# A mixture of experts without a combine stage: gated rows added to the result by accumulating scatters

**Profiler page.** The page is one execution under the profiler, slowest core; times in us unless marked ns, Lnnn a source line. Parts: engine busy times, 40 slices in busy tenths (PEclk is TensorE's granted clock), DMA queues, the critical chain, the costliest instruction groups (busy, mean ns, idle before and its releaser), DMA issues. The chain is left out here.

```text
span 3431.5 us, 50942 instructions
## 1 busy us (share of the span) xinstructions
PE 3270.4 (95%) x16755; PEld 2732.3 (80%) x16755; DVE 1935.2 (56%) x4244; ACT 1018.5 (30%) x1812; POOL 986.8 (29%) x894
## 2 busy tenths in 40 slices
PE   8878689999999999999999999997999999999898
PEld 6767568888888888888888888885888888888777
DVE  6862155555546455555546455545777766776432
ACT  3562333323232333323233333322222222222111
POOL 3910022222222222222222222224334442333120
PEclk9998889999999999999999999998999999999986
DMA  4459512111121211111121211103211222111498
GB/s 122 145 168 244 158 55 51 25 34 42 25 51 25 51 25 49 27 31 45 25 51 25 51 25 39 37 14 95 81 55 49 79 77 85 54 50 54 112 280 243
DMA packets 242493, 253.55 MB, mean 74 GB/s; under 512 B 82018, under 2 KB 207924, under 8 KB 240356
## 3 DMA queue, kind: packets, MB, share of 16 engines
q1 hardware_dynamic: 224374, 243.67, 25.6%
q10 hardware_dynamic: 17950, 8.46, 0.9%
q0 software_dynamic: 80, 0.26, 0.0%
HBM read 146.18 MB, written 106.17 MB: 74 GB/s over the span
## 5 line engine op out<-in xcount | busy, mean ns | idle before, releaser
L86 PE MATMUL ps_m<-a_hi,w_hi 128*128 128x504 f32 x2048 | 807.0, 394 | 20.9 <-DVE w_lo L840 20.9
L88 PE MATMUL ps_m<-a_hi,w_lo 128*128 128x504 f32 x2048 | 796.2, 389 | 0.0
L87 PE MATMUL ps_m<-a_lo,w_hi 128*128 128x504 f32 x2048 | 795.7, 389 | 0.0
L981 ACT ACTIVATE relu<-ps_m,rb 128x504 f32<-128x504 f32 x512 | 349.0, 682 | 1221.6 <-PE ps_m L88 1221.6
L950 POOL CAST a_part<-a_rest 128x504 bf16<-128x504 f32 x256 | 182.4, 712 | 1391.1 <-DVE a_rest L1104 1391.1
L86 PEld LDWEIGHTS ps_m<-a_hi,w_hi 128*128 128x128 f32 x2048 | 385.4, 188 | 99.4 <-DVE w_lo L840 21.3
L88 PEld LDWEIGHTS ps_m<-a_hi,w_lo 128*128 128x128 f32 x2048 | 384.9, 188 | 80.4
L87 PEld LDWEIGHTS ps_m<-a_lo,w_hi 128*128 128x128 f32 x2048 | 385.7, 188 | 75.3
L1101 DVE CAST a_part<-relu 128x504 bf16<-128x504 f32 x256 | 108.3, 423 | 597.9 <-ACT relu L981 597.9
L1608 PE MATMUL ps_o<-d_w,d_a_hi 128*128 128x512 f32 x1216 | 429.0, 397 | 0.0
L1522 ACT ACTIVATE d_relu<-ps_d,d_b 128x512 f32<-128x512 f32 (+1 forms) x320 | 213.9, 668 | 617.6 <-PE ps_d L88 498.9
(11 more groups left out here) (245 smaller groups left out, 4733.9 us busy)
## 6 DMA issues: line engine op xcount, KB each, us to landing
rows_scratch<-rows SPq DMA_DIRECT2D x32, 608.0 KB, 7.9
slots_scratch<-d_out SPq DMA_DIRECT2D x152, 128.0 KB, 1.7
d_rows<-rows_scratch SPq DMA_DIRECT2D x7, 2432.0 KB, 8.8
w_raw<-in_L_ffn_eW SPq DMA_DIRECT2D x16, 1024.0 KB, 8.2
e_slots<-slots_scratch SPq DMA_DIRECT2D x64, 256.0 KB
h_scratch<-xn SPq DMA_DIRECT2D x64, 252.0 KB
rows_in<-kern_scratch SPq DMA_DIRECT2D x32, 504.0 KB
c_h<-h_scratch SPq DMA_DIRECT2D x32, 504.0 KB
```

The source lines that it names most:

```text
L86: pe.matmul(out, w_hi, x_hi, start=start, stop=False)
L87: pe.matmul(out, w_hi, x_lo, start=False, stop=False)
L88: return pe.matmul(out, w_lo, x_hi, start=False, stop=stop)
L981: act.activation(relu[:, t % RELU], ps_m[t % MM][:, 0:GT], ACT.Relu, bias=bias[:, t:t + 1]).then_inc(relu_done, 1)
```

**Starting point.**

| what | us |
|---|---|
| time, median of 3 runs | 3435.32 (3433.64 to 3446.95) |
| the profiled execution's own time | 3433.46 |
| its span | 3431.5 |
| PE busy | 3270.4 (95%) |
| DVE busy | 1935.2 (56%) |
| ACT busy | 1018.5 (30%) |
| POOL busy | 986.8 (29%) |

**Reference program.**

```python
B, T, C, E, k = 128, 125+1, 256, 8, 2           # T: the token stage adds one step
capacity = int(T / E * 1.25)                    # 19
def _L0_ffn_ref(x, ...):
    h = relu(x @ rW1 + rb1)                     # 256 -> 1024
    h = relu(h @ rW2 + rb2)                     # 1024 -> 1024
    scales = softmax(h @ rW3 + rb3)             # 8 experts
    topk_scales, topk_experts = top_k(scales, k)
    e_flat = topk_experts.reshape(B, T * k)
    onehot = one_hot(e_flat, E)
    pos_excl = cumsum(onehot, axis=1) - onehot  # place in the expert's queue, per batch row
    pos = take_along_axis(pos_excl, e_flat)
    keep = pos < capacity
    dispatched[e, b, pos] = x where keep        # (E, B, 19, C)
    hh = relu(einsum('ebnc,ech->ebnh', dispatched, eW1) + eb1)
    eout = einsum('ebnh,ehc->ebnc', hh, eW2) + eb2
    gathered = eout[e_flat, b, pos] where keep
    return sum(topk_scales * gathered, over k)
h = tokens(x)                                   # conv of 32 taps, two projections
h = h + states(layernorm(h))                    # long convolution along time
h = h + _L0_ffn_ref(layernorm(h))               # h before the sum is called h2 below
```

**Change tried.** The combine stage goes, and with it the stored slots and the stored h2. The router stores h2 straight into the result. Beside the rows it gathers, by the same one-hot matrices, one metadata row per slot: the token's number, and the gate in three bf16 parts for each expert. Places are given to the tokens that did not choose an expert too, after the chosen ones, so that every one of the 19 slots of a batch row and expert names another token; an unchosen one has gate 0. In the experts stage the metadata of an expert is loaded and turned into row indices and gates; ScalarE scales each slot's 128 rows by the gate, and GpSimd adds them to the result by an indirect DMA with accumulation (152 of them, 128 rows of 1 KB each), two tiles behind. GpSimd waits at each expert's start until the scatters of the expert before have landed. The buffer of rows is doubled, and the split of the weights is put in two parts.

```diff
--- before.py
+++ after.py
...
                 wait(sp, h2_ready, g + 1)
-                sp.dma_start(h2_dram[:, bass.ds(g * GB, GB), :], h2[:]).then_inc(h2_stored, 16)
+                sp.dma_start(result[bass.ds(g * GB, GB)].rearrange("b t c -> t b c"), h2[:]).then_inc(h2_stored, 16)
...
+                wait(sp, meta_copied, g + 1)
+                sp.dma_start(meta_dram[bass.ds(g * P, P), :], meta[:]).then_inc(meta_stored, 16)
             def store_left(n):
                 sp.dma_start(y_dram[:, LEFT[n], P:C], y_left[:, LEFT[n], P:C]).then_inc(left_stored[n], 16)
...
                     act.copy(rows[:, n // GB, :, n % GB, :], bank_of(n).rearrange("p (e s) -> p e s", e=E))\
                        .then_inc(rows_copied, 1)
+                wait(act, meta_stored, 16 * g)
+                act.copy(meta[:], meta_ps).then_inc(meta_copied, 1)
...
+                ch.step(dve.tensor_scalar(unchosen[:], chosen[:].rearrange("p b e -> p (b e)"), -1.0, 1.0, ALU.mult, ALU.add))
...
             def slots(g):
-                at = place[:, bass.ds(g * GB * E, GB * E)]
-                wait(dve, pos_done, g + 1)
-                dve.tensor_scalar(key[:], chosen[:], -1000.0, 1000.0, ALU.mult, ALU.add).then_inc(route_chain, 1)
+                wait(dve, pos_done, 2 * (g + 1))
+                dve.scalar_tensor_tensor(place[:], turn_ps, w["token"][0:T, 0:1], unchosen[:], ALU.add, ALU.mult)\
+                   .then_inc(route_chain, 1)
                 dve.wait_ge(route_chain, (g + 1) * ROUTE_STEPS)
-                dve.tensor_tensor(at, pos_ps, key[:].rearrange("p b e -> p (b e)"), ALU.add)\
-                   .then_inc(place_ready, 1)
+                dve.tensor_tensor(place[:], pos_ps, place[:], ALU.add).then_inc(place_ready, 1)
...
+            def meta_of(g):
+                ch = Chain(dve, meta_chain, g * META_STEPS)
+                part = [meta_w[:, :, 1 + n * E:1 + (n + 1) * E] for n in range(3)]
+                ch.step(dve.tensor_tensor(gate[:], prob[:], chosen[:], ALU.mult))
+                ch.step(dve.tensor_copy(part[0], gate[:]))
+                ch.step(dve.tensor_tensor(gate_rest[:], gate[:], part[0], ALU.subtract))
+                ch.step(dve.tensor_copy(part[1], gate_rest[:]))
+                dve.tensor_tensor(part[2], gate_rest[:], part[1], ALU.subtract).then_inc(meta_w_ready, 1)
...
                 pe.matmul(pos_ps, w["earlier"][:], chosen_bf[:], start=True, stop=True).then_inc(pos_done, 1)
+                pe.matmul(turn_ps, w["balance"][:], chosen_bf[:], start=True, stop=True).then_inc(pos_done, 1)
...
+                        pe.matmul(bank_of(n), x2_part[part][:, b, c * P:(c + 1) * P], hot, start=(part == 0),
+                                  stop=(part == 2))
+                wait(pe, meta_w_ready, g + 1)
+                for b in range(GB):
+                    hot = onehot[:, b * E:(b + 1) * E, :].rearrange("p e s -> p (e s)")
+                    last = pe.matmul(meta_ps[32 * b:32 * (b + 1)], meta_w[:, b, :], hot, start=True, stop=True)
                 last.then_inc(rows_done, 1)
...
+    rows_dram, meta_dram = scratch["rows"], scratch["meta"]
+    result_rows = result.rearrange("b t c -> (b t) c")
+    by_batch = meta_dram.rearrange("(b r) s -> b r s", b=B)
...
-            def store(e, j):
-                for r in range(slots_of(j)):
-                    wait(sp, out_ready, e * CAP + j * SPT + r + 1)
-                    sp.dma_start(out_dram[bass.ds(e * CAP + j * SPT + r, 1)].rearrange("o b c -> b (o c)"), out[:, r])\
-                      .then_inc(out_stored[r], 16)
+            def load_meta(e, q):
+                wait(sp, meta_ready, e - 1)
+                sp.dma_start(meta_in[q][:, 0, :], by_batch[:, 0, bass.ds(e * CAP, CAP)]).then_inc(meta_loaded[q], 16)
+                sp.dma_start(meta_in[q][:, 1:4, :], gates[:, :, bass.ds(e, 1), :].rearrange("b n o s -> b (n o) s"))\
+                  .then_inc(meta_loaded[q], 16)
             sp.dma_start(b1_rows[:], A["L0_ffn_eb1"].rearrange("e (k p) -> (e k) p", p=P)).then_inc(b1_in, 16)
...
+            for s in range(2):
+                for r in range(SPT):
+                    sp.wait_ge(out_added[s][r], 16 * added_before(E // 2, 0, 0, s, r))
...
+            def scatter(i, q, j):
+                e, n = 2 * i + q, (q * TPE + j) % 2
+                if j == 0:
+                    wait_apart(pool, meta_ready, e + 1, passed_pool)
+                    for s in range(2):
+                        for r in range(SPT):
+                            wait_apart(pool, out_added[s][r], 16 * added_before(i, q, 0, s, r), passed_pool)
+                    pool.sem_inc(scattered, 1)
+                for r in range(slots_of(j)):
+                    at = j * SPT + r
+                    wait_apart(pool, scaled, e * CAP + at + 1, passed_pool)
+                    pool.indirect_dma_start(result_rows, bass.IndirectOffsetOnAxis(ap=row_at[q][:, at:at + 1], axis=0),
+                                            out[n][:, r], None, bounds_check=B * T - 1, compute_op=ALU.add)\
+                        .then_inc(out_added[n][r], 16)
             def split_x(e, j, q):
                 n = slots_of(j)
...
                     for j in range(TPE):
                         if not (first and q == 0 and j == 0):
                             split_x(2 * i + q, j, q)
+                        if j == 1 and not (last and q == 1):
+                            split_w1(2 * i + q + 1, 1 - q)
                         if j == 2 and not (last and q == 1):
-                            split_w(2 * i + q + 1, 1 - q)
+                            split_w2(2 * i + q + 1, 1 - q)
+                        if not (first and q == 0 and j < 2):
+                            scatter(*two_before(i, q, j))
             in_turns(pool, turn)
+            scatter(E // 2 - 1, 1, TPE - 2)
+            scatter(E // 2 - 1, 1, TPE - 1)
         @block.scalar
         def _(act):
...
+            def scale(i, q, j):
+                e, n = 2 * i + q, (q * TPE + j) % 2
+                if j == 0:
+                    wait_apart(act, meta_ready, e + 1, passed_act)
+                for r in range(slots_of(j)):
+                    at = j * SPT + r
+                    wait_apart(act, out_ready, e * CAP + at + 1, passed_act)
+                    act.activation(out[n][:, r], out[n][:, r], ACT.Copy, scale=gate[q][:, at:at + 1]).then_inc(scaled, 1)
...
+                                scale(*two_before(i, q, j))
             in_turns(act, turn)
+            scale(E // 2 - 1, 1, TPE - 2)
+            scale(E // 2 - 1, 1, TPE - 1)
...
+            def meta_of(i, q):
+                e = 2 * i + q
+                wait(dve, meta_loaded[q], 32 * (i + 1))
+                wait_apart(dve, scattered, e, passed_dve)
+                ch = Chain(dve, meta_steps, 2 * e)
+                ch.step(dve.tensor_scalar(row_at[q][:], meta_in[q][:, 0], w["first_row"][:, 0:1], None, ALU.add))
+                ch.step(dve.tensor_tensor(gate[q][:], meta_in[q][:, 1], meta_in[q][:, 2], ALU.add))
+                dve.tensor_tensor(gate[q][:], gate[q][:], meta_in[q][:, 3], ALU.add).then_inc(meta_ready, 1)
+            def add_bias(i, q, j):
...
-                    wait(dve, out_done, e * CAP + j * SPT + r + 1)
-                    wait(dve, out_stored[r], 16 * (e * (TPE if r < slots_of(TPE - 1) else TPE - 1) + j))
-                    dve.tensor_tensor(out[:, r], ps_o[r][:, C:2 * C], b2[:, q], ALU.add).then_inc(low_added, 1)
-                    wait(dve, low_added, e * CAP + j * SPT + r + 1)
-                    dve.tensor_tensor(out[:, r], ps_o[r][:, 0:C], out[:, r], ALU.add).then_inc(out_ready, 1)
+                    at = e * CAP + j * SPT + r + 1
+                    wait(dve, out_done, at)
+                    wait_apart(dve, out_added[s][r], 16 * added_before(i, q, j, s, r), passed_dve)
+                    dve.tensor_tensor(out[s][:, r], ps_o[r][:, C:2 * C], b2[:, q], ALU.add).then_inc(low_added, 1)
+                    wait(dve, low_added, at)
+                    dve.tensor_tensor(out[s][:, r], ps_o[r][:, 0:C], out[s][:, r], ALU.add).then_inc(out_ready, 1)
             def turn(i, first=False, last=False):
                 for q in range(2):
...
+                        if j == 0:
+                            meta_of(i, q)
                         if not (first and q == 0 and j == 0):
-                            add_bias(*before(e, j), q if j else 1 - q)
+                            add_bias(*one_before(i, q, j))
...
-def phase_combine(nc, scratch, w, place, gate, result):
...
-        phase_router(nc, A, scratch, w, raw, xn, place, gate, d)
-        phase_experts(nc, A, scratch, w, d)
-        phase_combine(nc, scratch, w, place, gate, result)
+        phase_router(nc, A, scratch, w, raw, xn, result, d)
+        phase_experts(nc, A, scratch, w, d, result)
...
```

(124 more changed lines are left out.)

153 lines of the change are left out of this document (7 added, 146 removed).

**Effect.** Change in run time: -5.6%.

The changed kernel took 3244.34 us (median of 4 runs, 3242.92 to 3245.54) against 3436.61 us before (4 runs, 3433.64 to 3446.95). The ratio is 0.9442, with a 95% interval of 0.9418 to 0.9465: 5.6% faster. The profiled execution took 3242.92 us, its span 3241.1.

The account below looks back on a forecast made before the run. It took TensorE to bound the kernel up to the experts' last store, with the combine stage standing alone after it. The terms summed as 3435 - 209 + 18 + 6 = 3250 us, range 3228 to 3330.

Parts of the forecast that it names:

- The 209 us are wholly on the path: Combine stage at the end, after the experts' last store: all its 209 us set the end and go.
- 18 us for the router's new matmuls: Router, on TensorE: 160 small matmuls in 32 groups, 36 us at most, estimated at half for overlap, add 18 us.
- 6 us for the tail: End of the kernel: the last three scalings, scatters and their landing replace the store and add 6 us.
- A scatter costs GpSimd 1 to 2 us: Experts, GpSimd's queue: no row prices an indirect scatter, so 1 to 2 us each was guessed.
- The experts stay as they are: Experts: GpSimd, busy 39 of 101 us per expert, has 62 us for 19 scatters, 3.3 us each; nothing added.
- The way to a slower kernel: Experts: 5 us scatters need 134 us of GpSimd per expert, delaying x splits; 264 us more, about 3514 us; slower 0.05.

**Why the prediction was right, and where a step of it failed.**

**The main cause of the measured outcome is that the combine stage was a block of 209 us alone at the end of the path, and it is gone.** The prediction read this from two rows: the last store of an expert's row at 3220.2 us and the first load of the stage at 3222.4, of a span of 3431.5. With that stage alone left out of the kernel before, the time fell by 203 us (196 to 210), and the stage in front of it kept its length within 2.2 us. The windows view of the combine stage, before, shows what the prediction says of it, that TensorE is slow there and the DMA engines are full (granted clock 0.77, DMA share 0.90):

```profile
3222.40:3431.50 209.10, 185.59 (x768) 151.95 (x768) 68.83 (x96) 33.69 (x64) 41.93 (x32) 0.77 0.90 254
```

The change as a whole gave 192 us (3436.61 to 3244.34). The trace puts what it gives back at 18.7 us: 11.2 up to the experts, 2.5 in them, 5.0 behind them.

The prediction was 3250 us against 3244.34. It counted 24 us to come back where the trace has 18.7, and nearly all of the difference is the router's term. Its terms, one by one:

- **The 209 us are wholly on the path.** Held, as above.
- **18 us for the router's new matmuls, half of their mean durations.** The mechanism was right, the size was off: up to the experts the change costs 11.2 us. (The whole of the mean durations is 35.2 us by the rows that the prediction used, not 36.) Five such matmuls per group, added to the kernel before and read by nobody, made the router 11.4 us longer, the changed kernel 11.5. A row's mean of 240 ns is the time from start to modelled end; the distance at which they pass is 71 ns, less than a third of it.
- **6 us for the tail, where the last scalings, scatters and their landing replace a store.** 5.0 measured. The last scatter starts at 3235.1, and the span ends 6.0 us later; in the median a scatter lands 3.9 us after its issue.
- **A scatter costs GpSimd 1 to 2 us, a guess.** The guess held: 1.65 us in the median, with 0.30 us before the next.
- **The experts stay as they are, because GpSimd has 62 us per expert free, 3.3 us for each scatter.** That nothing much is lost held: the stage became 2.5 us longer, and taking out all 152 scatters gave back only 3.5 us there. But the reason failed, and that the forecast of no loss came true was in part luck. An expert took 105.7 us before, not 101, by the distance of its row loads (six in 633.9 us, by the row below; from the first to the last store, 806 us, is less than eight whole experts), so there was even more free time. But the room is not the free time of GpSimd. With 29 scatters per expert instead of 19, together 57 us and well inside the 62, the kernel took 42 us more (50 by the ratios to the kernel before) and TensorE waited 17 times for the split of x that it needed next. With the same 29 scatters issued one tile later it took 3250.41 us, and those waits vanished. What the prediction left out is the order in GpSimd's queue: scatters that wait for the scaling, with the next split of x behind them.
- **The way to a slower kernel: a scatter of 5 us.** It needs less than that. With every scatter twice, 3.9 us per slot, one run took 3442.91 us, no faster than the kernel before (3426.85 us on that chip). By the prediction's sum, 39 + 19 times 3.9 = 113 us per expert instead of 101, eight experts would have added 96 us to 3244; 199 came. Part of the difference is that TensorE, made to wait, also ran at a granted clock of 0.93, not 1.00, and was busy for 54.5 us longer.

The row of the row loads before the change:

```profile
L1423 SPq DMA_DIRECT2D d_rows<-rows_scratch x7: 564/582/612, 2453.4 to 3087.3; - x7
```

The room that the change really had is read tile by tile. These are GpSimd and TensorE in one tile of the changed kernel (start and duration, us):

```profile
2635.32 1.56 POOL L1556 DMA_INDIRECT result<-d_out,d_row_at  x1 [3.91 <-ACT d_out L1619]
...
2641.26 1.76 POOL L1556 DMA_INDIRECT result<-d_out,d_row_at  x1 [0.30 <-issue]
2642.47 2.88 POOL L1573 CAST d_x_hi<-d_rows 128x512 fp32r<-128x512 f32 x2
2645.43 3.57 POOL L1579 TENSOR_TENSOR d_x_lo<-d_rows,d_x_hi 128x512 fp32r<-128x512 f32 x2
```

```profile
2628.91 0.40 PE L86 MATMUL ps_d<-d_x_hi,d_w_hi 128*128 128x512 f32 x1
...
2651.59 0.40 PE L86 MATMUL ps_d<-d_x_hi,d_w_hi 128*128 128x512 f32 x1
```

Layer 1 starts at 2628.91, the first scatter follows at 2635.32 when the scaling is done, the four scatters and the split end at 2649.00, and layer 1 of the next tile starts at 2651.59. That leaves 2.6 us of a tile of 22.7. The next tile, whose scaling comes earlier and whose following x has three slots, leaves 4.8 us. The tightest is another one, the second tile of an expert. Its split and the start of its layer 1:

```profile
2602.44 3.58 POOL L1579 TENSOR_TENSOR d_x_lo<-d_rows,d_x_hi 128x512 fp32r<-128x512 f32 x2
```

```profile
2606.73 0.40 PE L86 MATMUL ps_d<-d_x_hi,d_w_hi 128*128 128x512 f32 x1
```

The split ends at 2606.02, 0.7 us before TensorE takes it, and in seven of the eight experts this tile leaves 0.7 to 1.0 us. One more scatter with its gap takes 1.95 us. So by these rows the changed kernel stood less than one scatter away from making TensorE wait; a single further scatter was not tried.

**What to carry to other kernels.**

A stage that reads back what the stage before it has just stored, with an end and a beginning between them, can cost its whole length, as the 209 us here did. Where its work can be spread over engines with idle time in the stages before, little may come back: here 18.7 us, of which 11.2 are matmuls on the engine that binds. Whether an engine that is off the path has room is not read from its free share: look in one period of the loop for the chain that goes through its queue, what it waits for and what stands behind that, and count the slack there, in the tightest period and not in any one. Price small matmuls by the distance at which they pass, not by their mean duration.

**What the runs showed of the hardware.**

The accumulating scatter is cheap: 1.55 us for 128 rows of 1 KB in the tail, where VectorE does little, and at most 1.83 us beside VectorE's splits. The Trainium skill, page "SBUF — State Buffer", section "SBUF: two separate sides", says that GpSimd is locked out and cannot write its descriptors while VectorE runs a copy of the kind that takes the shared port. By the same page, section "A bandwidth-pool intuition that's wrong (but worth ruling out)", such a DMA went from about 620 to 3100 ns. The trace shows nothing of that size: 0.28 us at most in the changed kernel, and 0.57 with a second scatter for two slots of each tile (2.12 us for the longest scatter), less than the 0.69 us of VectorE's longer split instruction. That the added time is this lock is argued, not shown.

The tensor instructions of the two engines did hold each other up. VectorE's cast and GpSimd's two casts of x in the changed kernel (start and duration, us):

```profile
2598.01 0.43 DVE L1646 CAST d_a_hi<-d_relu 128x512 fp32r<-128x512 f32 x1 [0.20 <-ACT d_relu L1630]
...
2599.37 3.28 DVE L1646 CAST d_a_hi<-d_relu 128x512 fp32r<-128x512 f32 x1 [0.18 <-ACT d_relu L1630]
```

```profile
2599.45 2.90 POOL L1573 CAST d_x_hi<-d_rows 128x512 fp32r<-128x512 f32 x2
```

The same cast takes 0.43 us between scatters and 3.28 beside the two casts of GpSimd; it ends 0.30 us after the second of them. The Trainium skill, section "Who interferes with whom" of the same page, says that whichever of the two issues first has the shared port for a whole instruction and the other blocks. The trace agrees that one of the two stands still; on who comes first it differs, as VectorE's cast has the earlier start by 0.08 us and still waited for two instructions of GpSimd. The change made VectorE's experts 73 us busier (602.08 to 674.84 us). Some 25 us of them are the new metadata steps, which were held up too (1.51 and 1.60 us in the mean for the two first, against medians of 0.23 and 0.18 with 29 scatters per expert, where GpSimd was mostly scattering meanwhile). Without the scatters the added time was there all the same (682.70). With more scatters it was gone: VectorE was busy for 510.80 us with 29 per expert, less than before the change, while GpSimd was busier (652.54 against 549.62). So the scatters are not what holds VectorE up. A reading that fits, argued and not tried by itself, is that what counts is whether GpSimd's splits fall into the time of VectorE's splits, as they do in the changed kernel, where the splits of x queue behind the wait for the scaling.

TensorE paid for waiting with its clock: where every scatter was doubled, the granted clock of the experts was 0.93 against 1.00 in the changed kernel. After a wait of 6.16 us there the first matmuls passed 0.43 us apart, and the later ones of the same tile 0.23 us. The granted clock was 0.50 from 2656 to 2659 us and 1.00 from 2660 to 2664, which reads as the lower of its two levels (1.2 GHz) and then the upper (2.4).
